# A second stretch of early products in the middle of most tiles

### What is the reference?

```
# L0: alpha = softmax over the edges of a node; x = layernorm(x + sum(alpha * x[src]) + x @ loop_w)
# L1, each of two layers (h is x at first):
msg = (e_h + h[src]) @ W_r
agg = segment_sum(msg, dst)
h   = rrelu(agg * norm + self_msg)
# end: x = layernorm(x + h)
```

### What was edited?

There are now two kinds of stretch, "end" (as before, up to 20 products) and "mid" (up to 12 products, in tiles 12 to 48 but 16), placed between batches 4 and 5 of a tile. The mid stretch has its own buffer for the counts. By the two formulas the loop holds 317 products of kind end in 35 tiles and 328 of kind mid in 36 tiles, where it held 440 in 35 tiles; 580 products of the first layer, not 785, are left for after the loop.

```diff
-SLEN = 20
-EARLY, DONE_TO = {}, [t_ + 1 for t_ in range(NT)]
-for t_ in range(12, NT - 2):
-    room = min(SLEN, (HI - 1 - t_) * ND3 // TN - 3)
+SLEN = {"end": 20, "mid": 12}
+STRETCH, DONE_TO = {"end": {}, "mid": {}}, [t_ + 1 for t_ in range(NT)]
+for t_ in range(12, NT - 1):
+    for kind_ in ("end", "mid"):
+        room = min(SLEN[kind_], (HI - 1 - t_) * ND3 // TN - 3) if kind_ == "end" else SLEN[kind_]
...
+        held_mid = carve([P, SLEN["mid"], TN], BF16)
...
+            def pass_on(kind, t):           # ScalarE
+                act.wait_ge(s("ev"), seq(kind, t))
+                act.wait_ge(s("read_" + kind), STRETCHES[kind].index(t) + 1)
+                act.nop().then_inc(s("ev"), 1)
...
-                    for j in range(4, BT - 1):   # TensorE
-                        batch(t, j)
+                    batch(t, 4)
+                    if t in STRETCH["mid"]:
+                        stretch("mid", t)
+                    batch(t, 5)
                     x1_in(t)
-                    batch(t, BT - 1)
+                    batch(t, 6)
                     x1_node(t)
-                    if t in EARLY:
-                        early(t)
+                    if t in STRETCH["end"]:
+                        stretch("end", t)
...
-                    for j in range(5, BT):       # VectorE
-                        batch(t, j)
+                    batch(t, 5)
+                    if t in STRETCH["mid"]:
+                        stretch_sum("mid", t)
+                    batch(t, 6)
```

More of the change, by code:

```diff
@@ L72 @@
 L0_LINKS = 37
-SLEN = 20
-EARLY, DONE_TO = {}, [t_ + 1 for t_ in range(NT)]
-for t_ in range(12, NT - 2):
-    room = min(SLEN, (HI - 1 - t_) * ND3 // TN - 3)
[L77 to L82, removed]
+SLEN = {"end": 20, "mid": 12}
[3 more added lines that the diff above has]
+        room = min(SLEN[kind_], (HI - 1 - t_) * ND3 // TN - 3) if kind_ == "end" else SLEN[kind_]
+        r_ = max(range(2, 34), key=lambda r: (min(room, t_ - DONE_TO[r]), -r))
+        n_ = min(room, t_ - DONE_TO[r_])
+        if n_ >= 5:
+            STRETCH[kind_][t_] = (r_, DONE_TO[r_], DONE_TO[r_] + n_)
+            DONE_TO[r_] += n_
+STRETCHES = {kind_: sorted(STRETCH[kind_]) for kind_ in STRETCH}
 PIECES = []
@@ L116 @@
             SEQ["turned", t_ + 1] = len(SEQ)
-    if t_ in EARLY:
-        SEQ["early", t_] = len(SEQ)
+        if j_ == 4 and t_ in STRETCH["mid"]:
+            SEQ["mid", t_] = len(SEQ)
+    if t_ in STRETCH["end"]:
+        SEQ["end", t_] = len(SEQ)
 class Chain:
@@ L370, in seq, with held @@
             return SEQ[key]
-        def early_counts(n):
+        def held(kind, n):
+            if kind == "mid":
+                return held_mid[:, 0:n, :]
             flat = hs0.rearrange("p t f -> p (t f)")
@@ L464, in store_x1, with load_stretch @@
                 sp.dma_start(x1d[t * TN:(t + 1) * TN], yr[0:TN, t % 2, :]).then_inc(s("x1_stored"), 16)
-            def load_early(t):
-                r, h0, h1 = EARLY[t]
-                e = EARLY_TILES.index(t)
+            def load_stretch(kind, t):
+                r, h0, h1 = STRETCH[kind][t]
+                e = STRETCHES[kind].index(t)
                 if e >= 1:
-                    sp.wait_ge(s("pb"), seq("early", EARLY_TILES[e - 1]) + 1)
+                    sp.wait_ge(s("pb"), seq(kind, STRETCHES[kind][e - 1]) + 1)
                 sp.wait_ge(s("at_stored"), 32 * (r + 1))
-                sp.dma_start(early_counts(h1 - h0).rearrange("p h d -> p (h d)"), counts[r][:, h0 * TN:h1 * TN]).then_inc(s("ld_early"), 16)
+                sp.dma_start(held(kind, h1 - h0).rearrange("p h d -> p (h d)"), counts[r][:, h0 * TN:h1 * TN]).then_inc(s("ld_" + kind), 16)
             def load_piece(m):
@@ L496, in sp_fast @@
                     load_wide(t + 2, f2)
-                if t in EARLY:
-                    load_early(t)
+                for kind in ("mid", "end"):
+                    if t in STRETCH[kind]:
+                        load_stretch(kind, t)
                 if t + 1 < NT:
@@ L671, in act_fast @@
                     act.activation(hot[:, n % RING, :], hotb[:, c, :], ACT.Copy, scale=wexp[:, c:c + 1]).then_inc(s("wm"), 1)
-                if t - 1 in EARLY:
-                    act.wait_ge(s("early_read"), EARLY_TILES.index(t - 1) + 1)
-                    act.nop().then_inc(s("ev"), 1)
+                if t - 1 in STRETCH["end"]:
+                    pass_on("end", t - 1)
                 if t + 1 < NT:
@@ L694, in act_fast @@
                     types(t + 1)
-                    for j in range(4, BT - 1):
-                        batch(t, j)
+                    batch(t, 4)
+                    if t in STRETCH["mid"]:
+                        pass_on("mid", t)
+                    batch(t, 5)
                     node_t(t)
-                    batch(t, BT - 1)
+                    batch(t, 6)
                     node_a(0, t)
@@ L791, in batch, with stretch @@
                 r.then_inc(s("pb"), 1)
-            def early(t):
-                r_, h0, h1 = EARLY[t]
-                n = seq("early", t)
+            def stretch(kind, t):
+                r_, h0, h1 = STRETCH[kind][t]
+                n = seq(kind, t)
                 b_ = before(n)
-                held = early_counts(h1 - h0)
-                pe.wait_ge(s("ld_early"), 16 * (EARLY_TILES.index(t) + 1))
+                at = held(kind, h1 - h0)
+                pe.wait_ge(s("ld_" + kind), 16 * (STRETCHES[kind].index(t) + 1))
                 pe.wait_ge(s("hs_ready"), t)
                 for h in range(h0, h1):
-                    r = pe.matmul(b_[0:TN, 0:ND3], held[0:TN, h - h0, :], hs0[0:TN, h, :], start=(h == h0), stop=(h == h1 - 1))
+                    r = pe.matmul(b_[0:TN, 0:ND3], at[0:TN, h - h0, :], hs0[0:TN, h, :], start=(h == h0), stop=(h == h1 - 1))
                 r.then_inc(s("pb"), 1)
@@ L1183, in row_sum, with stretch_sum @@
                 v.scalar_tensor_tensor(a, bank[6][0:TN, 2 * D:ND3], n_, a, ALU.mult, ALU.add).then_inc(s("row_read"), 1)
[L1185 to L1188, removed]
+            def stretch_sum(kind, t):
+                r_ = STRETCH[kind][t][0]
+                b_ = slot(seq(kind, t))
+                v.wait_ge(s("pb"), seq(kind, t) + 1)
                 a, n_ = acc[0:TN, r_, :], norm[0:TN, r_:r_ + 1]
@@ L1191, in early_sum @@
                 link(v.scalar_tensor_tensor(a, b_[0:TN, D:2 * D], n_, a, ALU.mult, ALU.add))
-                v.scalar_tensor_tensor(a, b_[0:TN, 2 * D:ND3], n_, a, ALU.mult, ALU.add).then_inc(s("early_read"), 1)
+                v.scalar_tensor_tensor(a, b_[0:TN, 2 * D:ND3], n_, a, ALU.mult, ALU.add).then_inc(s("read_" + kind), 1)
             def batch(t, j):
@@ L1240, in dve_fast @@
                 weights(t)
-                if t - 1 in EARLY:
-                    early_sum(t - 1)
+                if t - 1 in STRETCH["end"]:
+                    stretch_sum("end", t - 1)
                 if more:
@@ L1270, in dve_fast @@
                     row_sum(t - 1)
-                    for j in range(5, BT):
-                        batch(t, j)
+                    batch(t, 5)
+                    if t in STRETCH["mid"]:
+                        stretch_sum("mid", t)
+                    batch(t, 6)
                 else:
```

### What does the profiler show before the change?

One profiled execution on the slowest core, in us unless ns is written; L12 is line 12 of the kernel. 1 busy time (PEld: TensorE's weight loads), 2 busy tenths in 40 slices (PEclk: granted clock), 3 DMA queues, 4 the chain that ended last, 5 costly groups with the idle time before them and its releaser, 6 DMA issues. The chain is left out here.

```text
span 4527.5 us, 45430 instructions
## 1 busy us (share of the span) xinstructions
PE 2338.0 (52%) x16208; PEld 1869.4 (41%) x16208; DVE 2046.2 (45%) x4577; ACT 1221.9 (27%) x3213; POOL 1640.5 (36%) x1774
## 2 busy tenths in 40 slices
PE   1253444344343434344453535445454645899998
PEld 1242333333333333333342424334342424777887
DVE  6263545454444545444453535344453535553332
ACT  0142323233232323232232323232232324331000
POOL 4635344443434353534344342534334352000111
PEclk9575656666677777667676767677676767999999
DMA  6223323232323232323232232323232232346665
GB/s 174 79 79 90 100 70 102 79 93 83 97 80 97 80 97 80 98 80 96 69 107 71 90 91 78 101 82 98 71 109 75 80 97 72 121 136 203 214 213 164
DMA packets 174832, 463.57 MB, mean 102 GB/s; under 512 B 87436, under 2 KB 102384, under 8 KB 154777
## 3 DMA queue, kind: packets, MB, share of 16 engines
q1 hardware_dynamic: 116050, 339.10, 21.4%
q0 software_dynamic: 56800, 120.65, 11.7%
q10 hardware_dynamic: 1752, 0.86, 0.1%
HBM read 362.61 MB, written 97.84 MB: 102 GB/s over the span
## 5 line engine op out<-in xcount | busy, mean ns | idle before, releaser
L546 POOL DMA_INDIRECT arena<-rows,srcw x1650 | 1568.1, 950 | 2192.7 <-PE bank L859 1681.5
L1089 DVE TENSOR_TENSOR arena<-bank,idx 128x2000 bf16<-128x2000 bf16 (+3 forms) x700 | 561.7, 855 | 1605.3 <-remote 1529.0
L789 PE MATMUL pair<-arena 128*128 128x250 bf16 x2500 | 456.5, 317 | 1490.5 <-DVE arena L1089 842.2
L789 PEld LDWEIGHTS pair<-arena 128*128 128x128 bf16 x2500 | 254.8, 109 | 1668.8 <-DVE arena L1089 900.3
L583 ACT ACTIVATE arena<-pair 99x264 f32<-99x264 f32 (+2 forms) x410 | 283.2, 712 | 2306.4 <-remote 2001.6
L934 PE MATMUL pair<-arena 125*125 125x384 bf16 x3285 | 551.4, 326 | 1.6 <-DVE arena L1286 1.6
L859 PE MATMUL bank<-arena 128*125 128x130 f32 x3300 | 499.8, 323 | 40.5 <-issue 28.3
L859 PEld LDWEIGHTS bank<-arena 128*125 128x125 f32 x3300 | 488.7, 229 | 44.2 <-issue 30.7
L671 ACT ACTIVATE arena<-arena,wexp 128x128 f32<-128x128 bf16 x1650 | 490.0, 396 | 47.1 <-remote 40.2
L934 PEld LDWEIGHTS pair<-arena 125*125 125x125 bf16 x3285 | 447.4, 136 | 103.3 <-issue 8.4
L766 PE MATMUL pair<-arena 128*125 128x200 bf16 x1650 | 242.8, 326 | 299.4 <-ACT arena L583 159.5
(11 more groups left out here) (248 smaller groups left out, 2258.4 us busy)
## 6 DMA issues: line engine op xcount, KB each, us to landing
arena<-counts SPq DMA_DIRECT2D x106, 812.5 KB, 4.5
counts<-arena SPq DMA_DIRECT2D x50, 1562.5 KB, 5.2
arena<-dst SPq DMA_DIRECT2D x50, 1056.0 KB
arena<-etype SPq DMA_DIRECT2D x50, 1056.0 KB
arena<-rows,srcw POOLq DMA_INDIRECT x1650
arena<-counts SPq DMA_DIRECT2D x14, 281.2 KB, 2.7
edge_terms<-arena SPq DMA_DIRECT2D x200, 12.4 KB
xt<-in_x_dram SPq DMA_DIRECT2D x50, 62.5 KB
```

Of the source, the lines that this page charges most:

```text
L546: pool.indirect_dma_start(out=rows[:, q, c, :], out_offset=None, in_=rows0, in_offset=bass.IndirectOffsetOnAxis(ap=srcw[:, q, c:c + 1], ax ...
L789: r = pe.matmul(group_of(n, gi), ohl[:, sl, gi * GC + c, :], ohm[:, sl, gi * GC + c, :], start=(c == 0), stop=(c == GC - 1))
L1089: return v.tensor_tensor(hot_.rearrange("p c (j t) -> p c j t", t=2), iotap[:, 0:w].rearrange("p (j t) -> p j t", t=2)[:, None, :, :].broa ...
```

### What were the times without the change?

| what | value |
|---|---|
| time, median of 3 (lowest to highest) | 4531.35 us (4528.12 to 4535.57) |
| the profiled execution: its time, its span | 4529.41 us, 4527.5 us |
| TensorE (PE) busy | 2338.0 us (52%) |
| VectorE (DVE) busy | 2046.2 us (45%) |
| GpSimd (POOL) busy, mostly the gathers | 1640.5 us (36%) |
| ScalarE (ACT) busy | 1221.9 us (27%) |
| products of stretches in the loop (L801) | 440 |
| products after the loop (L934 of the profile) | 3285 records |

### Faster or slower?

The kernel now needs 0.95% more time.

The changed kernel takes 4571.23 us (median of 9 runs, 4566.37 to 4606.64), the kernel before 4531.46 us (median of 10). The ratio is 1.0095, with a 95% interval of 1.0077 to 1.0114: slower by 0.95%, about 40 us. The profiled executions have spans of 4563.6 and 4527.5 us, 36.1 us apart. The granted TensorE clock averages 0.73 to 0.74 in these two and in all four experiments, so it does not tell the kernels apart.

What follows compares the result with a forecast made beforehand. The prediction took TensorE as the limit behind the loop and a serial chain without slack between batches 4 and 6 in it: near 60 us lost against 28 won, giving 4562 us, range 4516 to 4596.

Steps and rivals of the forecast that it cites:

- Behind the loop: After the loop, TensorE limits: 205 fewer products are worth 34.6 us at 0.169 us each, taken as 28 us.
- the deduction for rows that come near VectorE's own work: Behind the loop, shortened first-layer rows come closer to VectorE's three sums of 0.35 us and more: 28 us, not 34.6.
- One serial chain: In every loop turn, gathers end VectorE's 38.02 us standstill; TensorE idles there, and no slack lies between batches 4 and 6.
- The cost of a turn: In the loop, sums end 2.2 us late, end stretch 0.6 us shorter: about 1.6 us a turn in 35 turns.
- every turn: In the loop, every turn is one serial chain; about 1.6 us lost in each of 35 turns.

### Why was the prediction right?

The forecast was 4562 us, slower, as 60 us lost in the loop against 28 us won behind it. Measured are 4571.23 us; in the profile 65.8 us are lost in the loop and 29.0 us won behind it.

**Main cause.** A mid stretch, up to 12 early products between batches 4 and 5, stands where a turn has no slack. TensorE must run its products before batch 5, and VectorE must wait for them and add them before it makes the one-hot matrices of batch 6. All that follows moves with it, up to the tile's sum, the next gathers and the release. (The release is the start of VectorE's third batch; it ends a standstill, and in most turns it comes 46.7 us after the gathers' start.) From the release to the node matmul, the product behind batch 6 that makes the tile's node rows, turns 24 to 46 take 15.4 us on average where they took 13.0 us. With the loads of the mid stretches kept and their products and sums left out, the kernel took 4493.3 us: products and sums cost 78 us, more than the 29.0 us won behind the loop by the 205 products that they take away from there. Of the 78 us, about 26 are VectorE's order (sums moved behind batch 6's matrices: 4545.2 us), about 17 the sums (left out as well: 4528.4 us), and about 35 the products on TensorE with their turn in the buffers shared with the batches, which were left out together.

**Behind the loop (28 us forecast).** 205 products at 0.169 us would be 34.6 us; the deduction for rows that come near VectorE's own work was right in size. From the last exponential to the end it is 603.0 us where it was 632.0, and 602.9 us in each of the four variants that were run. That VectorE's work for each row is what took the missing 5.6 us was not tested.

**One serial chain (right from turn 24 on).** The forecast took one turn of tile 24 for all: one standstill of about 38 us, its end set by the gathers, and no slack between batches 4 and 6. With the mid stretch moved ahead of the row of the preceding tile, into the standstill, and its counts loaded a turn earlier, the kernel took 4513.5 us with all its work done, 58 us less than the changed one; in turns 24 to 46 its loop is 4.5 us shorter than before. So the room was there and not in the middle of the batches. TensorE is not idle in that standstill, though, as the forecast took it to be. The row ahead of batch 0 is recorded as ended 5.7 us after the first gather in tile 25 of the kernel before, but its end is signalled only after 41.7 us; more work in that queue leaves the release where it is from turn 24 on (46.8 to 47.7 us after the first gather with the stretch there, 46.6 to 47.0 without).

The order on VectorE that the forecast relied on is as the Trainium skill has it ("PSUM — Partial Sum Buffer", "Engine vs sequencer instructions"): the queues of ScalarE, VectorE and GpSimd are strictly first in, first out. The trace agrees: batch 6's matrices, which need nothing of the stretch, stood behind its wait of 53.2 us in 36 turns, and with them put ahead that wait fell to 4.5 us.

**The cost of a turn (1.6 us forecast).** In turns 24 to 46 the loop grew by 37.8 us, 1.64 us a turn. The parts agree as well: the node matmul comes 2.45 us later behind the release (forecast: 2.2 us), and from it to the next exponential, where the shorter end stretch lies, it is 0.70 us less (forecast: 0.6 us). A size that was set later, while the experiments were laid out, missed: the products on TensorE alone were put at 0.5 us a turn, and they cost about 35 us in 36 turns, 1.0 us each, because TensorE goes from them through batches 5 and 6 without a wait.

**The step that failed: "every turn".** The forecast gave all turns the shape of tile 24's, with one price. In turns 12 to 23 the loop grew by 23.9 us, 2.2 us for each of the 11 mid stretches, although these have 5 to 8 products and not nine. The kernel before has the full standstill only from tile 23 on. In tile 12 the release comes 24.9 us after the first gather, in tiles 17 to 22 43.8 to 45.3 us, and from tile 23 on 46.6 to 47.0 us. In the changed kernel it is at 46.7 us from tile 20 on, and over tiles 20 to 22 the release comes 7.0 us later in all; without these 7 us the growth is 1.5 us for each mid stretch. With the loads kept and the products and sums left out, the same three tiles give 7.2 us. First gather and release of tile 21, before and in that variant (44.6 and 46.7 us):

```profile
1739.30 0.95 POOL L546 DMA_INDIRECT arena<-rows,srcw  x1 [33.88 <-PE bank L859]
...
1783.87 1.80 DVE L1089 TENSOR_TENSOR arena<-bank,idx 128x2000 bf16<-128x2000 bf16 x2 [35.27 <-remote]
```

```profile
1741.13 0.94 POOL L554 DMA_INDIRECT arena<-rows,srcw  x1 [36.42 <-PE bank L871]
...
1787.81 1.80 DVE L1101 TENSOR_TENSOR arena<-bank,idx 128x2000 bf16<-128x2000 bf16 x2 [38.20 <-remote]
```

Why the release comes later there stays open: in the loop this variant differs from the kernel before by the loads and by what its end stretches hold, and the two were not taken apart. That the move into the standstill saved less in these turns (919.7 us against 928.0) fits this. There the stretch stands ahead of the row and of batch 0, whose end VectorE's third batch waits for, and so it delays a release that is not yet at its latest. In tile 13 the release came 46.0 us after the first gather and not at 30.6; in tile 16 of the same run, which has no mid stretch, it came at 37.6 us.

This error and the measured 9 us above the forecast have the same sign.

### What carries over to other kernels?

Before work is moved into a loop "because the engine is idle there", find the place in the turn where more work delays nothing, and what ends the waits there: TensorE, busy for half of the time, had no room between two batches of this kernel, where the stretches cost 48.9 us in 23 turns over their loads alone; a little earlier, in a standstill, the same stretches cost 6.6 us. Work that an in-order engine must wait for goes behind the work that it could do meanwhile; here that order alone was worth 26 us. And one turn in the middle of a run doesn't stand for all turns where their contents grow.

### What did the runs show of the hardware?

While the gathers run, TensorE is done far later than its rows say. In the run with the mid stretch in the standstill, seven products have a recorded busy time of 1.35 us from 1985.11. Yet ScalarE could take the products ahead of them, recorded as ended by 1984.5, only at 1987.61, and VectorE, which had waited 5.56 us for the seven, could add them only at 1990.53:

```profile
1985.11 1.35 PE L815 MATMUL pair<-arena 125*125 125x384 bf16 x7 [0.64 <-ACT arena L591]
...
1987.61 0.39 ACT L591 ACTIVATE arena<-pair 99x264 f32<-99x264 f32 x1 [2.55 <-PE pair L815]
...
1990.53 0.35 DVE L1206 SCALAR_TENSOR_TENSOR arena<-pair,norm,arena 125x128 f32<-125x128 f32 x1 [5.56 <-remote]
```

Outside the gathers VectorE followed the start of seven products after 1.34 us (2048.17 to 2049.51 in the changed kernel). The semaphore updates, whose times the trace keeps, show the rest of the standstill. In the kernel before, behind the gathers that start at 2045.29, TensorE's row is recorded from 2046.40 to 2051.01 and batch 0 to 2051.88; the update at the row's end came at 2087.03, the one at batch 0's end at 2091.97, and VectorE's third batch, which waits for batch 0, started at 2092.07. So the standstill is filled by TensorE's row and batch 0, and not by an idle TensorE. The last gather ended 41.0 us after the start of the first; in every kernel here no release of turns 24 to 46 came before 46.6 us.

The Trainium skill ("Perfetto Trace Analysis", "Summary: the profiler window per engine type") calls the end in TensorE's rows estimated, which fits. Why TensorE is slow during the gathers was not tested.
